# Placing each batch on its own and starting the expert quads at step eleven, in a fused attention and mixture-of-experts kernel

**Profile.** One profiled execution on the slowest core, in us unless ns is written; L12 is line 12 of the kernel. 1 busy time (PEld: TensorE's weight loads), 2 busy tenths in 40 slices (PEclk: granted clock), 3 DMA queues, 4 the chain that ended last, 5 costly groups with the idle time before them and its releaser, 6 DMA issues.

```text
span 474.5 us, 9780 instructions
## 1 busy us (share of the span) xinstructions
PE 367.4 (77%) x2489; PEld 320.6 (68%) x2489; DVE 264.9 (56%) x1283; ACT 284.0 (60%) x665; POOL 293.2 (62%) x317
## 2 busy tenths in 40 slices
PE   4757677688669999999999999889999999950000
PEld 3535555476459898898898899789999988850000
DVE  2687888888865669567477556312111112127691
ACT  2568576656676768768667445424555666655560
POOL 6122567777075237777777777777777777544561
PEclk9898799979888999999999999979999999995555
DMA  5876833333593434654485367299977799908992
GB/s 160 271 242 227 276 106 116 111 95 97 148 309 107 135 113 143 206 165 142 126 251 152 112 212 251 58 331 303 286 207 209 213 303 277 309 28 284 362 358 58
DMA packets 84646, 93.21 MB, mean 196 GB/s; under 512 B 8800, under 2 KB 64256, under 8 KB 84592
## 3 DMA queue, kind: packets, MB, share of 16 engines
q1 hardware_dynamic: 76176, 75.21, 51.6%
q0 software_dynamic: 8416, 17.38, 10.7%
HBM read 62.82 MB, written 29.75 MB: 195 GB/s over the span
## 4 chain that ended last, share of the span: by engine, by line
PE 47%; DVE 20%; DMA 10%; POOL 8%; issue 7%; ACT 3%; SPq 2%; ACTq 0%; POOLq 0%; DVEq 0%
PE bank L1176 19%; PE bank L1154 8%; DMA y_buf<-y_dram 4%; POOL rows_dram L468 4%; PE bank L1158 4%; PE bank L1160 3%; PE bank L1161 3%; DMA x_all<-in_x_dram 3%; POOL y_dram L437 3%; PE bank L1139 2%; DVE x_all L1007 2%; DVE upto L684 1%; DVE stats L739 1%; PE bank L1081 1%; DVE x_all L840 1%
## 5 line engine op out<-in xcount | busy, mean ns | idle before, releaser
L468 POOL DMA_INDIRECT rows_dram<-pay,row_i x128 | 124.6, 973 | 67.8 <-issue 36.6
L437 POOL DMA_INDIRECT y_dram<-y_sb,dest x135 | 129.4, 959 | 51.0 <-issue 36.0
L592 ACT ACTIVATE act_h<-bank,b_cols 128x512 f32<-128x512 f32 (+2 forms) x212 | 111.1, 532 | 69.4 <-PE bank L1161 41.6
L1176 PE MATMUL bank<-w_now,act_h 128*128 128x128 f32 x1080 | 149.6, 278 | 0.0
L1176 PEld LDWEIGHTS bank<-w_now,act_h 128*128 128x128 f32 x1080 | 142.2, 194 | 7.2
L962 DVE TENSOR_TENSOR y_sb<-bank,b_all 128x512 f32<-128x512 f32 (+2 forms) x53 | 26.4, 497 | 96.6 <-PE bank L1176 83.2
L1158 PE MATMUL bank<-xT_hi,w_now 128*128 128x512 f32 x100 | 47.4, 474 | 11.1 <-issue 10.2
L1154 PE MATMUL bank<-xT,w_small 128*128 128x128 f32 (+1 forms) x224 | 50.0, 320 | 1.9 <-ACT act_h L592 1.8
L1160 PE MATMUL bank<-xT_lo,w_now 128*128 128x512 f32 x100 | 40.6, 406 | 0.4 <-DVE xT_lo L942 0.4
L1161 PE MATMUL bank<-xT_hi,w_now 128*128 128x512 f32 x100 | 40.4, 404 | 0.0
L1154 PEld LDWEIGHTS bank<-xT,w_small 128*128 128x128 f32 x224 | 34.1, 190 | 6.4 <-ACT act_h L592 3.1
(11 more groups left out here) (151 smaller groups left out, 636.8 us busy)
## 6 DMA issues: line engine op xcount, KB each, us to landing
w_now<-in_L_ffn_W_dram SPq DMA_DIRECT2D x53, 256.0 KB, 4.7
w_now<-w_dram SPq DMA_DIRECT2D x25, 512.0 KB, 4.6
y_buf<-y_dram SPq DMA_DIRECT2D x16, 512.0 KB, 5.3
w_small<-in_L_ffn_W_dram SPq DMA_DIRECT2D x28, 256.0 KB, 3.9
xg<-rows_dram SPq DMA_DIRECT2D x25, 260.0 KB
x_all<-in_x_dram SPq DMA_DIRECT2D x16, 256.0 KB, 4.5
adj_ring<-in_adj_dram SPq DMA_DIRECT2D x16, 256.0 KB, 4.0
w_dram<-y_sb SPq DMA_DIRECT2D x8, 512.0 KB, 4.2
```

Of the source, the lines that this page charges most:

```text
L437: pool.indirect_dma_start(y_dram, bass.IndirectOffsetOnAxis(ap=dest[:, q % DESTS, t:t + 1], axis=0), y_sb[:, q % YS, t, :], None).then_inc ...
L468: pool.indirect_dma_start(rows_dram, bass.IndirectOffsetOnAxis(ap=row_i[:, k, j * G + g:j * G + g + 1], axis=0), pay[:, j % SLOTS, g, :], ...
L592: act.activation(act_h[:, i % 2, c, 0:rows_of(i)], bank[5 + c % 2][:, 0:rows_of(i)], ACT.Gelu, bias=column(b1_cols, which_expert, c)).then ...
L1176: last = pe.matmul(bank[out_bank(q)][:, t * D:(t + 1) * D], act_h[:, q % 2, c, t * P:(t + 1) * P], w2_now[:, q % W2S, c * P:(c + 1) * P], ...
```

**Timings so far.**

| what | value |
|---|---|
| device time, median of 3 (lowest, highest) | 475.14 us (475.07, 479.71) |
| profiled execution, time and span | 476.51 us, 474.5 us |
| mean granted clock of TensorE | 0.908 |
| busy: TensorE, VectorE, ScalarE, GpSimd | 367.4, 264.9, 284.0, 293.2 us |
| row scatters (L468) | 128, 973 ns each |
| output scatters (L437) | 135, 959 ns each |
| first plan, first link to the table of starts | 114.37 to 117.44 us |
| first and last split of a full quad (L580) | 129.2 and 333.7 us |
| TensorE's last matmuls end (L1176) | 421.9 us |

**Computes.**

```python
x = x + gnn(layernorm(x), adj, W, a)
# gnn: h = x @ W; e = leaky_relu(h @ (a1 + a2)); att = softmax(where(adj > 0, e, NEG)); elu(att @ h)
x = x + ffn(layernorm(x), ...)
# ffn: gate = xf @ Wg + bg; top_w, top_i = top_k(gate, 2); top_w = softmax(top_w)
#      out += w_dense[:, e] * (gelu(xf @ W1[e] + b1[e]) @ W2[e] + b2[e])   for e in range(8)
```

**Patch.**

- Every batch is a group of its own (before: six alone, then pairs, the last two alone), and every batch from the fifth on has its own phase. MOST falls from eight graphs to four, and one scan serves all experts.
- ZONE falls from 13 to 11, so ten steps of 21 hold two quads each (before: eight).
- The first phase covers batches 0 to 4 and three quads; it is planned in step 10, after batch 5 is placed (batches are counted from 0). Registers for quads are loaded phase by phase.
- In a step of the zone, the links of `choose` and of `plan` are issued in turns.
- GpSimd's rule for how many output scatters stand before a batch's rows is rewritten; from step 18 on it stays at 14 quads.
- The last two adjacency loads are issued among the quads' loads, and the pads take their rows from the totals once the attention has ended.

```diff
-    EARLY = [6, 8, 10, 12, 14, NB]
+    EARLY = list(range(5, NB + 1))
...
-    ZONE = 13
+    ZONE = 11
     STEPS = NB + 5
-    LOADED = [(0, 1)] + [(q, min(q + 4, NQ)) for q in range(1, NQ, 4)]
+    LOADED = [(start, end) for _, start, end in PHASES[:-2]] + [(q, min(q + 4, NQ)) for q in range(FULL, NQ, 4)]
...
-        MOST = 2 * G
+        MOST = G
...
-        ALONE = 6
-        GROUPS = [(j, j + 1) for j in range(ALONE)] + [(j, j + 2) for j in range(ALONE, NB - 2, 2)] + [(NB - 2, NB - 1), (NB - 1, NB)]
+        GROUPS = [(j, j + 1) for j in range(NB)]
...
+            def load_adjacency(t):
+                wait(sp, mask_made, t - RING + 1)
+                sp.dma_start(adj_ring[:, t % RING], adj_dram[t]).then_inc(adj_in[t % RING], 16)
...
-                wait(sp, mask_made, t - RING + 1)
-                sp.dma_start(adj_ring[:, t % RING], adj_dram[t]).then_inc(adj_in[t % RING], 16)
+                if t < ZONE + RING:
+                    load_adjacency(t)
...
-                if i == FULL - 1:
+                late = ZONE + RING + (i - 2 * LOADS + 1) // 2
+                if i >= 2 * LOADS - 1 and i % 2 == 1 and late < NB:
+                    load_adjacency(late)
+                if i == FULL - 2:
 
                     sp.wait_ge(pad_made, 1)
-                    sp.wait_ge(experts_known, len(PHASES))
+                    sp.wait_ge(pads_known, 1)
...
                     start, end = LOADED[load_of(i)]
+                    sp.wait_ge(experts_known, phase_of(end - 1) + 1)
...
-                if t < ZONE or t == STEPS - 2:
-                    return 0
-                return iterations(t)[0] - 1 if t < STEPS - 2 else iterations(t)[0] - 3
+                return max(min(2 * (t - ZONE), 2 * (STEPS - ZONE) - 6), 0)
...
-                link(dve.tensor_tensor(ends[:], total[:], base[:, 0:E], ALU.add))
+                yield from linked(dve.tensor_tensor(ends[:], total[:], base[:, 0:E], ALU.add))
...
+            def run(*chains):
+
+                for _ in itertools.zip_longest(*chains):
+                    pass
...
-                for _ in choice(n):
-                    pass
-                plan_after(group_ending(t - 6))
+                run(choice(n), plan_after(group_ending(t - 6)))
...
+            link(dve.tensor_tensor(ends[:], total[:], base[:, 0:E], ALU.add))
+            dve.tensor_copy(pad_row[:], ends[:]).then_inc(pads_known, 1)
+            dve.wait_ge(pads_known, 1)
             for i in range(AFTER, NQ + 2):
```

More of the change, by code:

```diff
@@ L1 @@
+import itertools
 from contextlib import ExitStack
@@ L228, in gat_moe @@
         sent = [sem(f"sent{i}") for i in range(SLOTS)]
-        experts_known = sem("experts_known")
+        experts_known, pads_known = sem("experts_known"), sem("pads_known")
         gap_exp, gates_made = sem("gap_exp"), sem("gates_made")
@@ L300, in register_of @@
         def register_of(quad):
-            return 0 if quad == 0 else 1 + (quad - 1) // 4 % 2 * 4 + (quad - 1) % 4
+            k, start = next((k, start) for k, (start, end) in enumerate(LOADED) if quad < end)
+            return k % 2 * 4 + quad - start
         def column(t, reg, c):
@@ L334, in _ @@
                                  pad[:, 0:SPARE].rearrange("p e t c -> p e (t c)")).then_inc(spare_out, 16)
-            start_at = [sp.alloc_register(f"row_at{i}") for i in range(9)]
-            of_expert = [sp.alloc_register(f"weights_of{i}") for i in range(9)]
+            start_at = [sp.alloc_register(f"row_at{i}") for i in range(8)]
+            of_expert = [sp.alloc_register(f"weights_of{i}") for i in range(8)]
             for r in range(WR):
@@ L573, in _ @@
                 copy_x2T(t - 4)
-            regs = [act.alloc_register(f"bias_of{i}") for i in range(9)]
+            regs = [act.alloc_register(f"bias_of{i}") for i in range(8)]
             def turned_high(q):
@@ L680, in choose @@
                 wait(dve, seated, n)
[L681 to L685, removed]
+                v = [t[:].rearrange("p e b -> p (e b)") for t in (upto, reset, member)]
+                dve.tensor_tensor_scan(v[0], v[1], v[2], 0.0, ALU.mult, ALU.add).then_inc(scanned, 1)
             def choice(n):
@@ L893, in plan @@
-                link(dve.tensor_tensor(step, at[:, 1:E + 1], at[:, 0:E], ALU.subtract))
-                link(dve.scalar_tensor_tensor(step, left, -float(unit), step, ALU.mult, ALU.add))
-                link(dve.tensor_tensor(beyond, quad[:, 0:number].unsqueeze(1).to_broadcast(shape),
-                                       upto_left.unsqueeze(2).to_broadcast(shape), ALU.is_ge))
-                link(dve.tensor_tensor(rows_beyond, beyond, step.unsqueeze(2).to_broadcast(shape), ALU.mult))
-                link(dve.tensor_reduce(expert[:, start:end], past[:, 0, 0:E - 1, 0:number].rearrange("p e s -> p s e"), AX.X, ALU.add))
@@ new lines, in plan @@
+                yield from linked(dve.scalar_tensor_tensor(quads_i[:, 0, :], ends[:], float(0 if full else unit - 1), at[:, 0:E], ALU.add, ALU.subtract))
+                yield from linked(dve.tensor_scalar(quads_i[:, 1, :], quads_i[:, 0, :], unit.bit_length() - 1, None, ALU.logical_shift_right))
+                yield from linked(dve.tensor_copy(left, quads_i[:, 1, :]))
+                yield from linked(dve.tensor_tensor_scan(upto_left, ones[:, 0:E], left, 0.0, ALU.mult, ALU.add))
+                yield from linked(dve.tensor_tensor(step, at[:, 1:E + 1], at[:, 0:E], ALU.subtract))
@@ new lines, in plan @@
+                yield from linked(dve.scalar_tensor_tensor(step, left, -float(unit), step, ALU.mult, ALU.add))
+                yield from linked(dve.tensor_tensor(beyond, quad[:, 0:number].unsqueeze(1).to_broadcast(shape),
+                                       upto_left.unsqueeze(2).to_broadcast(shape), ALU.is_ge))
+                yield from linked(dve.tensor_tensor(rows_beyond, beyond, step.unsqueeze(2).to_broadcast(shape), ALU.mult))
+                yield from linked(dve.tensor_reduce(expert[:, start:end], past[:, 0, 0:E - 1, 0:number].rearrange("p e s -> p s e"), AX.X, ALU.add))
@@ L904, in plan @@
+                yield from linked(dve.tensor_reduce(start_f[:, 0:number], rows_beyond.rearrange("p e s -> p s e"), AX.X, ALU.add))
+                yield from linked(dve.tensor_copy(expert_i[:, start:end], expert[:, start:end]))
+                yield from linked(dve.tensor_tensor(start_f[:, 0:number], start_f[:, 0:number], at[:, 0:1].to_broadcast([P, number]), ALU.add))
                 dve.scalar_tensor_tensor(start_i[:, start:end], quad[:, 0:number], float(unit), start_f[:, 0:number], ALU.mult, ALU.add
@@ L907, in plan @@
                 if full:
[L909 to L912, removed]
+                    yield from linked(dve.tensor_tensor(before, left, upto_left, ALU.subtract))
+                    yield from linked(dve.tensor_scalar(before, before, float(number), 0.0, ALU.add, ALU.max))
+                    yield from linked(dve.tensor_tensor(before, before, left, ALU.min))
+                    yield from linked(dve.scalar_tensor_tensor(at[:, 0:E], before, float(unit), at[:, 0:E], ALU.mult, ALU.add))
             def plan_after(n):
                 if n is not None and phase_after(n) is not None:
-                    plan(phase_after(n))
+                    yield from plan(phase_after(n))
+            def run(*chains):
+                for _ in itertools.zip_longest(*chains):
+                    pass
             for t in range(ZONE):
@@ L933, in _ @@
                     place(n)
-                plan_after(group_ending(t - 6))
-            regs = [dve.alloc_register(f"bias2_of{i}") for i in range(9)]
+                run(plan_after(group_ending(t - 6)))
+            regs = [dve.alloc_register(f"bias2_of{i}") for i in range(8)]
             def turned_low(q):
@@ L997, in _ @@
                 if i - AFTER < 3:
-                    plan(len(PHASES) - 3 + i - AFTER)
+                    run(plan(len(PHASES) - 3 + i - AFTER))
             dve.wait_ge(gap_exp, 1)
```

**Effect.** Run time went up by 0.99%.

| | before | changed |
|---|---|---|
| device time, median of 9 | 476.76 us | 482.08 us |
| lowest, highest | 475.07, 479.71 us | 480.82, 482.96 us |
| ratio, 95% interval | | 1.0099 [1.0076, 1.0122] |
| span and granted clock of the profiled execution | 474.5 us, 0.908 | 481.1 us, 0.905 |

The changed kernel is about 1% slower: the ratio lies at the edge of "within 1%", and its interval reaches past it. The time lies inside the range (469 to 484.5 us), 4.6 us above the predicted 477.5.

What follows compares the result with a forecast made beforehand. TensorE, nearly full in mixed steps, and GpSimd's 263 indirect DMAs were taken as bounds. Some 8 us saved, given back by start, late rows and lower clock, made 475 + 2.5 = 477.5 us, range 469 to 484.5.

Steps and rivals of the forecast that it cites:

- within 1%: The predicted outcome that the changed kernel's time stays within 1% of the kernel before, given chance 0.53.
- the sum: The forecast's total: 475 us for the kernel before plus 2.5 us, giving 477.5 us.
- TensorE saves about 8 us by mixing four more quads: Steps 11 and 12: two mixed steps of 19.7 us replace 10.3 us each plus 27.2 us of quads, saving some 8.
- Quads start at 117.5 us: Start of the quads: after plan, register loads and rows, at about 117.5 instead of 129.2 us, attention waiting 8 us.
- The first mixed step takes 23 us: First step mixing attention with quads: 23 us as in the kernel before, the next 19.7.
- the slower case: Empty start and two stalls cost clock, interleaved choice and plan lengthen the steps: 483 us; chance of slower 0.27.
- Batch 6 placed at about 141 us, GpSimd idle for 22 us: After the first two mixed steps' start: batch six placed about 141 us, GpSimd idle some 22 us from 119.
- Quads 17 and 19 wait 2.6 and 3.8 us for their rows: Late mixed steps: GpSimd owes 20.2 us of DMAs per step, so these quads are ready at 280 and 300 us, late.
- No wait at the last batch: End of GpSimd's scatters: batch 15's rows done at 313 us against 303.7, with no stall counted behind them.
- Longer chains on VectorE lengthen the steps: Mixed steps: interleaved choice and plan make them longer, part of the way to 483 us; chance of slower 0.27.
- The rest stays, 141 us: From the last full quad's split to the end: unchanged at 141 us.

**Why the prediction was right, and where its 4.6 us went.**

**The main cause of the outcome.** Starting the expert quads at step 11 left TensorE waiting at their start, and that cost the most. It had 8.0 us without work for the first quad's rows and 1.6 us for its weights, then ran at a granted clock of 0.50 until 130 us, so that the first mixed step ended 34.7 us after step 10; 23.4 us is what the first mixed step took before. With one more, earlier phase of a single quad and the early plans issued in turns with the choice, the wait was gone, the clock held at 1.00 across the start, and the kernel took 474.1 us against 482.1, ratio 0.9943 to the kernel before. Second came GpSimd's queue: with only the outputs of two quads moved behind batch 13's rows the kernel took 477.25 us. These two losses, 7.4 and 3.8 us by the ratios, are together a little more than the 9.5 us that everything but the scan cost. Against them stands one gain that the prediction overlooked: a single scan for all experts, worth 4.7 us by itself (470.97 us when it alone was put into the kernel before).

**The time inside the range: partly luck.** The prediction stood on 475.1 us, the median of three executions of the kernel before; the median of nine is 476.8, so 1.6 of the 4.6 us are the base. The rise was forecast at 2.5 us and measured 5.3 by the medians (4.7 by the ratio). That it is no more is due to the scan, which the sum did not have. Without it the change would have cost 9.5 us, about 486 us, just above the range (an estimate from the two ratios).

**TensorE saves about 8 us by mixing four more quads: not gained.** The sum put steps 11 and 12 at 19.7 us each instead of 10.3, and took off the 27.2 us that four quads cost behind the attention. The mixed steps 12 to 16 did take 19.7 us each; before, steps 14 to 16 took 19.7, 19.0 and 19.7. But the start ate the saving. Beside the kernel before with only the single scan put in, steps 11 to 13 took 74.1 us against 42.7, 31.4 us more for quads worth 27.2: 4.2 us lost. Steps 14 to 19 took 2.0 us more. From the end of step 19 to the split of the last full quad it was 50.9 us against 69.6, only 18.7 less with four quads fewer left, so 8.5 us were lost there, much of it in the waits at quads 19 and 23.

**Quads start at 117.5 us: 4.8 us too late.** They started at 112.7. The step that failed was to let the attention steps ahead of the change run as before. The diff also replaced eight short scans by one, 2.86 us against 0.24 the first time and about 0.7 against 0.24 us later, so step 10 ended at 103.5 and not 108.1 us. The wait itself was sized rightly, 8 us.

**The first mixed step takes 23 us: 2.6 us too short.** From the first split to its end it took 25.6 us, with the clock at 0.50 for more than 17 of them. The prediction took the step's length from the kernel before, where its mean granted clock was 0.85, and gave a lower clock at the start only a place in the slower case; here it started behind 8 us of idle time.

**Batch 6 placed at about 141 us, GpSimd idle for 22 us: near, in part by luck.** It was placed at 138.3 us, after 24.25 us of idle GpSimd. The quads started 4.8 us sooner than forecast and the first mixed step was 2.6 us longer, which partly cancels.

**Quads 17 and 19 wait 2.6 and 3.8 us for their rows: right in kind, off in size.** Quad 17 hardly waited. Quad 19 was split after 6.37 us of idle ScalarE where 1.43 is usual, about 5 us. The cause is the one given: 16 scatters a step at 1.26 us each are 20.2 us, more than a step, so the rows fall behind by half a microsecond a step, and more in the shorter last ones. With batch 13's rows sent ahead of two quads' outputs, the wait at quad 19 was gone. (The whole count, 263 scatters at 1.26 us, is 331 us and not the 333 that the prediction gave; nothing was worked out from it.)

**No wait at the last batch: wrong, and the largest loss left out.** The sum let GpSimd scatter on without a rest and had the last rows done at 313 us, with no wait behind them. They were done at 321 us, and ScalarE waited 4.94 us before the split of quad 23, where 0.53 is usual. Engines are in order, so TensorE's wait at quad 19 also held the attention behind it. Batch 15 could be placed only at 311 us, and GpSimd, which had kept the outputs of quads 14 and on for later, sat idle for 10.8 us. The pads, moved ahead of quad 23's loads, fell into the same stretch, and the last row scatter landed in 6.3 us. With the pads put back behind those loads it landed in 2.3 us, but quad 24 then waited, and the kernel took 483.7 us. So the pads say which quad waits, and their place is not what made the kernel slower. The Trainium skill, "DMA: Bandwidth & Descriptors", section "SWDGE vs HWDGE vs iDMA", says that each DMA engine takes its queues in turn; the two landings fit that, and the shares of the queues within one engine were not looked at.

**Longer chains on VectorE lengthen the steps: hardly.** That was part of the slower case. With the links of plan and choice one behind the other in each mixed step, 3.3 us more on VectorE, steps 12 to 19 grew by 1.9 us in all. The kernel took 486.8 us, 4.7 more, mostly for the later placement of the last batch, but far from the 500 that a pace set by VectorE would give.

**The rest stays, 141 us: right.** From the last full quad's split to the end it was 141.2 us, against 140.8 before (and 143.0 with only the single scan put into the kernel before).

What stays open is the value of single placement with a later start of the quads. With the start put back to step 13 and the other parts left as changed, the kernel took 500.2 us, but VectorE waited 18.9 us for adjacency loads, which that run held up itself, and two attention steps were 7.8 us longer. No run changed both the start and GpSimd's order, so that their gains add is not shown.

**What to carry to other kernels.**

Overlapping one stage with another earlier is worth its saving only if the first unit's data is loaded when the slot opens: count from the last producer through plan, register loads, and DMA, and remember that with in-order engines the wait holds everything and moves every later stage; here a slow clock came behind it too. Even with the start covered, this change (474.1 us) did not beat the single scan by itself (471.0 us). When an engine issues a fixed number of equal instructions at a fixed pace, read its idle stretches first, and put what the next consumer needs ahead of what can wait. Look through a large diff for the small unrelated edit, here one scan for eight, which gained 4.7 us by itself and hid half of the loss.

**What was not expected of the hardware.**

- Eight scans of 5 elements took 2.86 us the first time in a run and about 0.70 us later; one scan of 40 elements, which does the same work, took 0.24 us, and one of 72 took 0.31. At this size eight instructions for one cost far more than 32 elements more. Nothing here explains the slow first group.
- The lower clock of TensorE outlasted its cause. After 8 us with 0.49 us of work, the granted clock stayed at 0.50 from 112 to 130 us, although TensorE was busy for 13.7 of these 18 us; it was 0.99 in the next 9 us. Without the gap, with TensorE busy for 4.78 of 8 us, it was 1.00, and 0.79 in the 8 us behind that.
- The last of a batch's row scatters (128 rows) landed in 2.3 us with the DMA engines 17% busy, and in 6.3 to 8.6 us with eight writes of 260 KB issued around it and the DMA engines 81% busy or more.
